# Down products of the last three steps by halves in two banks, and row 0's output by ScalarE and GpSimd

## What was changed

In the last three steps of row 1, TensorE no longer adds to the row's accumulator bank: the down products of steps 21 and 22 go, by halves of 256 columns, into the two banks that receive the last step's. The accumulator ends with step 20, and VectorE takes x1 plus it at step 22. Both halves of row 0's output product stand behind step 23's gate and up products; ScalarE copies them out of PSUM, GpSimd adds the bias, and VectorE has no part in it.

```diff
@@ -122,7 +122,7 @@
         bias23 = sb("bias23", [P, B, P])
         x2_part = sb("x2_part", [P, T])
         x2T = sb("x2T", [P, B, T])
-        out_raw = sb("out_raw", [P, NT // 2, D])
+        out_raw = sb("out_raw", [P, 2, NT // 2, D])
         out_sb = sb("out_sb", [P, B, NT, D])
 
         ones_bf16 = nc.const_aps.tensor(1.0, (P, P), BF16)
@@ -206,7 +206,7 @@
         out_ps_ready = sem("out_ps_ready")
         out_ready = sem("out_ready")
         out_raw_ready = sem("out_raw_ready")
-        out01_ready = sem("out01_ready")
+        out0_ready = sem("out0_ready")
         out01_done = sem("out01_done")
 
 
@@ -217,6 +217,8 @@
         SUMS_AT = {s: 2 if s in (10, 12, 14, 16) else 1 for s in range(6, 18)}
         MASK_AT, X2_AT, FOLD_AT, W23_AT, OUT0_AT = 18, 19, 20, 22, 23
         LAST = STEPS - 1
+
+        SUMMED = LAST - 3
 
         def x1_columns(b, half):
             n = T // len(x1_ps[b])
@@ -266,11 +268,11 @@
 
             out_v = out.rearrange("b (p n) d -> b p n d", n=NT)
             first, second = slice(0, NT // 2), slice(NT // 2, NT)
+            sp.wait_ge(out0_ready, 1)
+            sp.dma_start(out_v[0][:, first], out_sb[:, 0, first]).then_inc(out_done, 16)
             sp.wait_ge(out_ready, 1)
-            sp.dma_start(out_v[0][:, first], out_sb[:, 0, first]).then_inc(out_done, 16)
+            sp.dma_start(out_v[1][:, second], out_sb[:, 1, second]).then_inc(out_done, 16)
             sp.wait_ge(out_ready, 2)
-            sp.dma_start(out_v[1][:, second], out_sb[:, 1, second]).then_inc(out_done, 16)
-            sp.wait_ge(out_ready, 3)
             sp.dma_start(out_v[1][:, first], out_sb[:, 1, first]).then_inc(out_done, 16)
             sp.wait_ge(out_done, 3 * 16)
 
@@ -322,9 +324,10 @@
                                             ident[:].rearrange("p (a t) -> p a t", a=1).to_broadcast([P, 2 * B, P]),
                                             ALU.add).then_inc(wres_ready, 1)
             pool.wait_ge(bias23_ready, 1)
-            pool.wait_ge(out_raw_ready, 1)
-            nc.gpsimd.tensor_tensor(out_sb[:, 0, NT // 2:], out_raw[:], bias23[:, 0:1].to_broadcast([P, NT // 2, P]),
-                                    ALU.add).then_inc(out01_ready, 1)
+            for half, js in enumerate((slice(0, NT // 2), slice(NT // 2, NT))):
+                pool.wait_ge(out_raw_ready, half + 1)
+                nc.gpsimd.tensor_tensor(out_sb[:, 0, js], out_raw[:, half], bias23[:, 0:1].to_broadcast([P, NT // 2, P]),
+                                        ALU.add).then_inc(out0_ready, 1)
 
         @block.scalar
         def _(act):
@@ -394,10 +397,11 @@
                         .then_inc(a3_ready, 1)
 
 
-            act.wait_ge(out_ps_ready, 2)
-            nc.scalar.activation(out_raw[:].rearrange("p n o -> p (n o)"), out_ps[0][1][:, 0:T // 2], ACT.Copy) \
-                .then_inc(out_raw_ready, 1)
-            act.wait_ge(out01_ready, 1)
+            for half in range(2):
+                act.wait_ge(out_ps_ready, half + 1)
+                nc.scalar.activation(out_raw[:, half].rearrange("p n o -> p (n o)"), out_ps[0][half][:, 0:T // 2],
+                                     ACT.Copy).then_inc(out_raw_ready, 1)
+            act.wait_ge(out0_ready, 2)
             act.dma_start(out.rearrange("b (p n) d -> b p n d", n=NT)[0][:, NT // 2:], out_sb[:, 0, NT // 2:]) \
                 .then_inc(out01_done, 16)
             act.wait_ge(out01_done, 16)
@@ -510,12 +514,12 @@
                 nc.vector.tensor_tensor(h_lo[:, s % H_SLOTS], up_ps[s % UPS][:],
                                         h_hi[:, s % H_SLOTS].bitcast(F32), ALU.subtract).then_inc(h_lo_ready, 1)
 
-            def output(b, half):
+            def output(half):
                 m = NT // 2
-                dve.wait_ge(out_ps_ready, 2 * b + (half if b == 0 else TAIL_ORDER.index(half)) + 1)
-                nc.vector.tensor_tensor(out_sb[:, b, half * m:(half + 1) * m],
-                                        out_ps[b][half][:, 0:m * P].rearrange("p (n o) -> p n o", n=m),
-                                        bias23[:, b:b + 1].to_broadcast([P, m, P]), ALU.add).then_inc(out_ready, 1)
+                dve.wait_ge(out_ps_ready, 3 + TAIL_ORDER.index(half))
+                nc.vector.tensor_tensor(out_sb[:, 1, half * m:(half + 1) * m],
+                                        out_ps[1][half][:, 0:m * P].rearrange("p (n o) -> p n o", n=m),
+                                        bias23[:, 1:2].to_broadcast([P, m, P]), ALU.add).then_inc(out_ready, 1)
 
             routing_weights()
             for s in range(STEPS):
@@ -549,20 +553,20 @@
                     dve.wait_ge(bias3_in, 16)
                     nc.vector.tensor_tensor(bias23[:], fold_ps[:, 0:B * P].rearrange("p (b o) -> p b o", b=B),
                                             bias3_row[:].to_broadcast([P, B, P]), ALU.add).then_inc(bias23_ready, 1)
-            dve.wait_ge(bias23_ready, 1)
-            output(0, 0)
-
-            dve.wait_ge(down_done, LAST)
-            dve.wait_ge(x1_ready, 2)
-            nc.vector.tensor_tensor(x2_part[:], acc_ps[1][:], x1[:, 1], ALU.add).then_inc(x2_part_ready, 1)
+                if s == LAST - 1:
+
+                    dve.wait_ge(down_done, SUMMED + 1)
+                    dve.wait_ge(x1_ready, 2)
+                    nc.vector.tensor_tensor(x2_part[:], acc_ps[1][:], x1[:, 1], ALU.add).then_inc(x2_part_ready, 1)
             dve.wait_ge(x2_part_ready, 1)
             for n, half in enumerate(TAIL_ORDER):
                 ts = HALVES[half]
                 dve.wait_ge(last_down_done, n + 1)
                 nc.vector.tensor_tensor(x2T[:, 1, ts], last_ps[half][:, 0:T // 2], x2_part[:, ts], ALU.add) \
                     .then_inc(x2_ready, 1)
+            dve.wait_ge(bias23_ready, 1)
             for half in TAIL_ORDER:
-                output(1, half)
+                output(half)
 
         @block.tensor
         def _(pe):
@@ -658,20 +662,40 @@
                 mm(acc_ps[b][:], w_hi[:, ws, 2, cols], h_hi[:, i], start=s % HALF == 0, stop=False)
                 mm(acc_ps[b][:], w_lo[:, ws, 2, cols], h_hi[:, i], start=False, stop=False)
                 pe.wait_ge(h_lo_ready, s + 1)
-                mm(acc_ps[b][:], w_hi[:, ws, 2, cols], h_lo[:, i], start=False, stop=s % HALF == HALF - 1 or s == LAST - 1) \
+                mm(acc_ps[b][:], w_hi[:, ws, 2, cols], h_lo[:, i], start=False, stop=s in (HALF - 1, SUMMED)) \
                     .then_inc(down_done, 1)
+
+            def down_apart(s):
+
+                b, k = UNITS[s // NC]
+                ws, c, i = weight_set(b, k), s % NC, s % H_SLOTS
+                cols = slice(c * P, (c + 1) * P)
+                pe.wait_ge(w_lo_ready, 3 * ws + 3)
+                pe.wait_ge(h_hi_ready, s + 1)
+                if s == SUMMED + 1:
+
+                    pe.wait_ge(gelu_done, STEPS - 1)
+                    pe.wait_ge(h_lo_ready, s + 1)
+                for half in TAIL_ORDER:
+                    mm(last_ps[half][:, 0:T // 2], w_hi[:, ws, 2, cols], h_hi[:, i, HALVES[half]],
+                       start=s == SUMMED + 1, stop=False)
+                for half in TAIL_ORDER:
+                    mm(last_ps[half][:, 0:T // 2], w_lo[:, ws, 2, cols], h_hi[:, i, HALVES[half]], start=False, stop=False)
+                pe.wait_ge(h_lo_ready, s + 1)
+                for half in TAIL_ORDER:
+                    last = mm(last_ps[half][:, 0:T // 2], w_hi[:, ws, 2, cols], h_lo[:, i, HALVES[half]],
+                              start=False, stop=False)
+                last.then_inc(down_done, 1)
 
             def down_last():
 
                 b, k = UNITS[LAST // NC]
                 ws, c = weight_set(b, k), LAST % NC
                 pe.wait_ge(w_in[ws][2], 16)
-                pe.wait_ge(gelu_done, STEPS - 1)
-                pe.wait_ge(h_lo_ready, STEPS - 2)
                 for n, half in enumerate(TAIL_ORDER):
                     pe.wait_ge(h_ready, LAST + n + 1)
                     mm(last_ps[half][:, 0:T // 2], w_raw[:, ws, 2, c * P:(c + 1) * P], h_last[:, HALVES[half]],
-                       start=True, stop=True).then_inc(last_down_done, 1)
+                       start=False, stop=True).then_inc(last_down_done, 1)
 
             def output(b, half):
                 if b == 1:
@@ -734,11 +758,12 @@
                     pe.wait_ge(x2_ready, 1)
                     pe.wait_ge(w23_ready, 1)
                     output(0, 0)
-                if s == OUT0_AT + 2:
                     pe.wait_ge(bias23_ready, 1)
                     output(0, 1)
                 if s - LAG == LAST:
                     down_last()
+                elif s - LAG > SUMMED:
+                    down_apart(s - LAG)
                 else:
                     down(s - LAG)
```

## What the kernel has to compute

```python
x = x + (x @ W_base.T + b_base + lora(x, cond))              # layer 0
x = x + sum(w_e * mlp_e(x) for e in top2(cond)) + mlp_shared(x)  # layer 1
#   mlp(x) = (gelu(x @ gate) * (x @ up)) @ down, inner size 512
w_bot = einsum('bg,got->bot', cond, weight * mask)           # layers 2 and 3
x = x + x @ w_bot.T + bias
```

## The kernel as it stood

| what | value |
|---|---|
| time, median of 3 runs | 67.28 us (67.16 to 67.33) |
| profiled execution, its own time | 67.91 us |
| its span | 65.9 us |
| TensorE (PE) busy | 61.7 us, 94% |
| VectorE (DVE) busy | 48.6 us, 74% |
| ScalarE (ACT) busy | 37.6 us, 57% |
| GpSimd (POOL) busy | 25.4 us, 39% |
| chain that ended last, by engine | PE 83%, DMA 6%, DVE 5% |

### Its profile

The page is one execution under the profiler, slowest core; times in us unless marked ns, Lnnn a source line. Parts: engine busy times, 40 slices in busy tenths (PEclk is TensorE's granted clock), DMA queues, the critical chain, the costliest instruction groups (busy, mean ns, idle before and its releaser), DMA issues.

```text
span 65.9 us, 1126 instructions
## 1 busy us (share of the span) xinstructions
PE 61.7 (94%) x309; PEld 51.3 (78%) x309; DVE 48.6 (74%) x97; ACT 37.6 (57%) x73; POOL 25.4 (39%) x28
## 2 busy tenths in 40 slices
PE   5989989999999999999999999999999999999830
PEld 5978768888888888888888888888888888888520
DVE  0161498777699587399999979979899945949650
ACT  0374336699987973997778664456644665160200
POOL 4010079558758676877555950000007000000400
PEclk9999999999999999999999999999999999999999
DMA  0797999999999300000000000000000000000224
GB/s 0 97 235 222 376 318 346 347 291 288 296 340 319 121 2 0 0 10 0 0 0 0 0 0 0 0 10 0 0 0 0 0 0 0 0 0 0 80 97 142
DMA packets 8708, 6.48 MB, mean 98 GB/s; under 512 B 1408, under 2 KB 7168, under 8 KB 8704
## 3 DMA queue, kind: packets, MB, share of 16 engines
q1 hardware_dynamic: 7984, 6.16, 32.0%
q10 hardware_dynamic: 720, 0.27, 1.8%
HBM read 5.91 MB, written 0.52 MB: 98 GB/s over the span
## 4 chain that ended last, share of the span: by engine, by line
PE 83%; DMA 6%; DVE 5%; issue 1%; ACT 1%; DVEq 0%; ACTq 0%
PE up_ps L642 9%; PE gate_ps L645 8%; PE up_ps L645 8%; PE up_ps L648 8%; PE acc_ps L659 8%; PE acc_ps L661 8%; PE acc_ps L658 8%; PE gate_ps L642 8%; PE gate_ps L648 8%; DMA b_nat<-in_L_cond_Bs 6%; DVE w_hi L443 1%; PE gate_ps L579 1%; DVE out_sb L516 1%; PE up_ps L596 1%; PE up_ps L684 1%
## 5 line engine op out<-in xcount | busy, mean ns | idle before, releaser
L288 POOL TENSOR_TENSOR w_lo<-w_raw,w_hi 128x512 fp32r<-128x512 f32 x15 | 19.3, 1292 | 11.4 <-ACT w_hi L350 7.9
L377 ACT ACTIVATE gelu_g<-gate_ps 128x512 f32<-128x512 f32 x24 | 14.3, 598 | 15.1 <-PE gate_ps L648 14.4
L510 DVE TENSOR_TENSOR h_lo<-up_ps,h_hi 128x512 fp32r<-128x512 f32 x23 | 15.7, 682 | 0.2
L502 DVE SCALAR_TENSOR_TENSOR up_ps<-up_ps,route_w,gelu_g 128x512 f32<-128x512 f32 x15 | 11.4, 758 | 5.5 <-PE up_ps L648 5.2
L370 ACT ACTIVATE h_hi<-up_ps 128x512 fp32r<-128x512 f32 x23 | 13.7, 595 | 0.6 <-DVE up_ps L500 0.6
L642 PE MATMUL up_ps<-x_hi,w_hi 128*128 128x512 f32 x24 | 9.3, 395 | 0.3 <-DVE w_hi L443 0.3
L658 PE MATMUL acc_ps<-h_hi,w_hi 128*128 128x512 f32 x23 | 9.4, 409 | 0.0
L645 PE MATMUL gate_ps<-x_hi,w_lo 128*128 128x512 f32 x24 | 9.2, 390 | 0.0
L648 PE MATMUL up_ps<-x_lo,w_hi 128*128 128x512 f32 x24 | 9.2, 390 | 0.0
L645 PE MATMUL up_ps<-x_hi,w_lo 128*128 128x512 f32 x24 | 9.2, 390 | 0.0
L661 PE MATMUL acc_ps<-h_lo,w_hi 128*128 128x512 f32 x23 | 9.0, 390 | 0.0
(11 more groups left out here) (104 smaller groups left out, 77.8 us busy)
## 6 DMA issues: line engine op xcount, KB each, us to landing
w_raw<-in_L_cond_skill_gate SPq DMA_DIRECT2D x4, 256.0 KB, 4.4
w_raw<-in_L_cond_skill_up SPq DMA_DIRECT2D x4, 256.0 KB, 4.8
w_raw<-in_L_cond_skill_down SPq DMA_DIRECT2D x4, 256.0 KB, 5.2
gw<-in_L_cond_weight SPq DMA_DIRECT2D x2, 512.0 KB, 6.4
x_nat<-in_x SPq DMA_DIRECT2D x2, 256.0 KB, 4.9
out<-out_sb SPq DMA_DIRECT2D x3, 128.0 KB, 1.7
w_raw<-in_L_cond_shared_gate SPq DMA_DIRECT2D x1, 256.0 KB, 5.4
w_raw<-in_L_cond_shared_up SPq DMA_DIRECT2D x1, 256.0 KB, 5.6
```

What stands on the lines that cost most here:

```text
L288: nc.gpsimd.tensor_tensor(w_lo[:, ws, m], w_raw[:, ws, m], w_hi[:, ws, m].bitcast(F32), ALU.subtract).then_inc(w_lo_ready, 1)
L377: nc.scalar.activation(gelu_g[:, s % GELUS], gate_ps[s % GATES][:], ACT.Gelu_apprx_tanh) \
L502: nc.vector.scalar_tensor_tensor(up[:], up[:], route_w[:, b, k - 1:k], gelu_g[:, s % GELUS], ALU.mult, ALU.mult).then_inc(h_ready, 1)
L510: nc.vector.tensor_tensor(h_lo[:, s % H_SLOTS], up_ps[s % UPS][:], h_hi[:, s % H_SLOTS].bitcast(F32), ALU.subtract).then_inc(h_lo_ready, 1)
```

## Timing with the edit

The kernel now needs 1.2% more time.

The changed kernel took 68.19 us (median of 6 runs, 67.81 to 68.57) against 67.31 us (6 runs, 67.16 to 67.71): ratio 1.0116, interval 1.007 to 1.0163. It is slower by about 0.8 us. A ratio here is not the quotient of two medians: it takes in all runs but those, two of a kernel at most, over 1.5% above the fastest of their kernel. Yet the changed kernel's profiled execution has a shorter span than the one of before, 65.7 against 65.9 us, and the first expert-layer weights landed late in the profile of before: the cast of them waits for that transfer until 7.56 us, where in the profile after it runs at 6.87. A single span therefore says little here, and the tail is read from a common point, the down product of step 20.

What follows compares the result with a forecast made beforehand. The prediction took the kernel's end to be bound by TensorE. With 0 removed from the path and 0 added, it forecast 67.22 us, practically the time before, with a range of 66.85 to 67.50.

Steps and rivals of the forecast that it cites:

- a sum of zero on the path: Whole change: 0 removed from the path and 0 added, so practically the time before.
- the chain is TensorE's, back to back: Kernel's end, step 23's products to the last down product: the chain of waits holds only TensorE's matmuls.
- what leaves it at the end is put in earlier: Row 0's second output half, 0.45 us, moves two steps forward; TensorE still does it, before step 21's down products.
- twelve products of 256 columns cost what six of 512 do: Down products of steps 21 and 22: 12 x 0.115 = 1.38 us against 6 x 0.23 = 1.38.
- the sum of 0.68 us fits into VectorE's wait: VectorE's sum, from 60.60 us, fits the 0.94 us it waits for the last step's up product.
- only slack is freed: The sum used to end at 61.28, its reader started at 61.53: 0.25 us of slack freed, no wait shortened.
- row 0's output, by ScalarE and GpSimd, leaves earlier and costs nothing on the path: Both engines are idle enough for row 0's output, which leaves earlier, before the two transfers that end the run.
- Removed from the path: 0; added: 0: Closing sum over the kernel's tail: the change neither shortens nor lengthens the path.
- products held by their weight loads: Steps 21 and 22: narrow products up to 0.15 us each, 0.42 us more, 67.70 us; slower by over 0.3%: 0.16.

## Afterwards

### Why the prediction was wrong

It forecast 67.22 us and practically no change, by a sum of zero on the path (which gives 67.28; the 0.06 us less had no term); measured were 68.19 us, slower by 1.2%.

The main cause is a load of instructions that comes while the last two stores are about to leave, and holds the last of them. It is taken to be TensorE's, because other pieces of TensorE's warm-up alone make it go. In the first trace of the changed kernel it stands at about 62.5 us, as TensorE does its last products, and the last store's issue takes 0.61 us in place of 0.37; in the second it stands at 63.1 us and the issue takes 1.11. With TensorE's order of the changed kernel but the old route for row 0 the load is there as well, the issue takes 1.11 us, and the ratio is 1.0112. With the tail left as it is and six products fewer in the warm-up the load is gone, the issue takes 0.43 us, and the ratio falls to 1.0028, where the changed kernel itself had 1.0101 when it was measured again. So about 0.73% or 0.5 us is the load's, worked out as the difference of these two; by their two intervals together it can be 0.2 to 0.8 us. The traces fit: 2.4 to 2.9 us pass from the last add to the end of the span with the load, and 2.2 to 2.3 us in every kernel without it there.

The Trainium skill, "Runtime: NRT & Kernel Launch", section "Instruction fetch mechanics", says that an engine's program comes in blocks of 16 KiB over a DMA queue of its own, and that crossing into a block is mostly hidden. The traces agree on the block (0.02 MB each) and on the two loads in mid-kernel: in the changed kernel they stand at 18.6 and 43.8 us, and TensorE is busy all the time from 17 to 21 and from 42 to 46. At the end, under two stores that everything waits for, the load was not hidden and cost about 0.5 us. "DMA: Bandwidth & Descriptors" of the Trainium skill, section "Queues, rings and completion order", says that a DMA engine turns from one queue to another only between whole packets. That fits the two traces with an issue of 1.11 us: the load is one packet of 1.1 us, and the first store's last packets moved at 8 to 16 GB/s behind it. In the first trace of the changed kernel nothing trickles, and the load is over at 63.5 us, before the store's data move. No trace here names the engine.

Point by point:

- That the chain is TensorE's, back to back, and that what leaves it at the end is put in earlier: right. From step 20's down product to row 1's sum it took 4.96 us after and 4.91 before.
- That twelve products of 256 columns cost what six of 512 do: nearly. 0.12 us each, 1.44 in place of 1.38; and with them and the early sum alone the ratio to the kernel before was 0.9999 (0.9965 to 1.0033).
- That the sum of 0.68 us fits into VectorE's wait and that only slack is freed: right, 0.34 us were left of that wait.
- That row 0's output, by ScalarE and GpSimd, leaves earlier and costs nothing on the path: right for the engines. But the route makes both programs an instruction longer, and 0.15 us are added outside the recorded span. The kernel before with one idle instruction more on each of the two engines had the same: 2.13 to 2.21 us outside the span against 1.97 to 2.08.
- "Removed from the path: 0; added: 0" is the step that failed. It counted engine time and waits up to the last two stores, took those stores to run as before, and did not count what a changed program brings besides: the load (0.5 us) and the 0.15 us. With the 0.06 us of the narrow products they make 0.7 us, as the second measurement of the changed kernel has it (1.01% of 67.44 us). That the three add up is no further proof, since the load's share was worked out from the same measurement.
- The strongest way to a slower kernel was taken to be products held by their weight loads, 67.70 us. The kernel did become slower, but not by this mechanism: at 0.12 us each the products were hardly held.

What stays open: what decides when the load comes. The kernel with the narrow products alone has the same number of instructions on every engine as the one with row 0's second output product moved forward, and has no load; the kernel before with six products more has it at 66.9 us, behind the end. So it is not the number alone, and the place where the program lies was not varied. How the load holds the last store is shown in part: a late DMA engine fits two of the three traces with a load there, and in the third the second store comes late in a way that the trace does not show. Which of ScalarE's and GpSimd's instructions adds the 0.15 us was not tried apart either.

### What to carry to other kernels

When a rearranged tail comes out slower and the chain of engines does not show it, read the instruction row of the DMA queues and the issue times of the last stores, before against after. A load at the end can be moved by a few instructions far away: in this case other pieces of the same warm-up took away most of the loss. Slack freed in front of an engine that already waits for TensorE is worth nothing: with the narrow products and the early sum alone the time was 0.9999 of that before.

### What the runs showed that was not expected

- With a 16 KB load of instructions of about 1 us before it, the last store was held by 0.2 to 0.7 us (issue of 0.61 to 1.11 us in place of 0.37 to 0.43).
- The same kind of load behind the last store, after the recorded span, left the median as it was (ratio 1.0), though the profiled execution had 2.41 us outside the span in place of 2.00 to 2.09.
- One instruction more on ScalarE and one on GpSimd, run while both were idle, added 0.15 us to the time outside the recorded span, with nothing to see in the tail.
- Two stores issued 0.38 us apart have 0.43 us for the second issue, and 0.45 us apart 0.37; the changed kernel with the shorter warm-up gives the first pair of numbers, the kernel before the second.
